# TensorE adds the residual inside the out-projection's accumulation, the second norm reads PSUM, and the preamble is reordered

## The edit

The residual (`res`, the sum of input, bias and norm terms that GpSimd makes) is multiplied by a scaled identity into the PSUM tiles of the out-projection ahead of its own products. The statistics, the centring and the normalising read PSUM; `res` is written by two scalings beside them. The bias row of the fused weights, the folds, the z products and their splits change places in the preamble, a small split of the router's bias moves ahead, three GpSimd instructions (`zsel`, `cwx`, `idf16`) move behind the power, pieces of `EARLY` change places, one split of a down piece moves from the norm to behind the router, and spins go from 7, 12, 3, 8 to 4, 6, 0, 18.

```diff
-EARLY = [gate_piece(0), down_piece(0), gate_piece(1), gate_piece(2), gate_piece(3), down_piece(1), gate_piece(4),
+EARLY = [gate_piece(0), gate_piece(1), down_piece(0), gate_piece(2), gate_piece(3), down_piece(1), gate_piece(4),
          down_piece(2), down_piece(3)]
...
 (GpSimd)
+            g.tensor_scalar(id_big[:], idf[:], 2 * ES, None, ALU.mult).then_inc(s["idb_set"], 1)
             pool.wait_ge(s["ld_rsd"], 16)
...
-            g.memset(cwx[:], 0.0).then_inc(s["cx_const"], 1)
-            g.tensor_copy(idf16[:], idf[:]).then_inc(s["cx_const"], 1)
-            g.tensor_copy(zsel[:]...).then_inc(s["cx_const"], 1)
             pool.wait_ge(s["ve2_set"], 1)
             g.tensor_tensor(rstd2[:], ve2[:], mhalf[:, 0:NT], ALU.pow).then_inc(s["rstd2_set"], 1)
+            g.tensor_scalar(zsel[:]..., 1.0, None, ALU.mult).then_inc(s["cx_const"], 1)
+            g.memset(cwx[:], 0.0).then_inc(s["cx_const"], 1)
+            g.tensor_scalar(idf16[:], idf[:], 1.0, None, ALU.mult).then_inc(s["cx_const"], 1)
...
 (ScalarE)
-            act.wait_ge(s["wz_ps"], 1)
-            act.wait_ge(s["nws_set"], 1)
-            a(wz_h[:], FB[:, 0:P], ACT.Copy, scale=nws[:, 0:1]).then_inc(s["wz_hi"], 1)
             act.wait_ge(s["symb_ps"], 1)
...
             a(val[:, 0, :], VB[:, 0:TH], ACT.Copy, scale=1.0 / KSC).then_inc(s["v_hi"], 1)
+            act.wait_ge(s["wz_ps"], 1)
+            act.wait_ge(s["nws_set"], 1)
+            a(wz_h[:], FB[:, 0:P], ACT.Copy, scale=nws[:, 0:1]).then_inc(s["wz_hi"], 1)
...
-            for i in EARLY[2:5]:
+            for i in EARLY[2:4]:
                 split_hi(i)
...
-            split_hi(EARLY[5])
+            split_hi(EARLY[4])
...
-            split_hi(EARLY[6])
+            split_hi(EARLY[5])
             act.wait_ge(s["lg_ps"], 1)
             a(pr[:], CV[:, 0:NT * E]..., ACT.Sigmoid, scale=1.0 / ES).then_inc(s["pr_set"], 1)
...
             a(pn[:, 0, :], pr[:, 0, :], ACT.Copy, scale=rs[:, 0:1]).then_inc(s["pn_set"], 1)
+            split_hi(EARLY[6])
...
 (VectorE; wz_l and zb move from ahead of the taps to behind tap 1, z_lo from behind tap 2 to behind tap 5,
  win_l and the low half of hnT to ahead of gmat and jbc, rrtr to ahead of the gating)
-            dve.wait_ge(s["base_set"], 1)
+            x2 = [(Y, VB)[t][:, 0:D] for t in range(NT)]
             for t in range(NT):
                 dve.wait_ge(s["o_ps"], t + 1)
-                e.scalar_tensor_tensor(out=res[:, t, :], in0=(Y, VB)[t][:, 0:D], scalar=0.5 / ES, in1=res[:, t, :], op0=ALU.mult,
-                                       op1=ALU.add).then_inc(s["x2_set"], 1)
-            for t in range(NT):
-                dve.wait_ge(s["x2_set"], t + 1)
-                e.bn_stats(st2[:, t, :], res[:, t, :]).then_inc(s["stats2"], 1)
+                e.bn_stats(st2[:, t, :], x2[t]).then_inc(s["stats2"], 1)
...
-            e.tensor_scalar(ve2[:], mv2[:, :, 1], 1e-5, None, ALU.add).then_inc(s["ve2_set"], 1)
-            e.tensor_scalar(h0[:, 1, :], res[:, 1, :], mv2[:, 1, 0:1], None, ALU.subtract).then_inc(s["cen_set"], 1)
+            e.tensor_scalar(ve2[:], mv2[:, :, 1], 1e-5 * (2 * ES) ** 2, None, ALU.add).then_inc(s["ve2_set"], 1)
+            e.tensor_scalar(h0[:, 1, :], x2[1], mv2[:, 1, 0:1], None, ALU.subtract).then_inc(s["cen_set"], 1)
...
-            split_lo(EARLY[1])
+            for t in range(NT):
+                e.tensor_scalar(res[:, t, :], x2[t], 0.5 / ES, None, ALU.mult).then_inc(s["x2_set"], 1)
             dve.wait_ge(s["rstd2_set"], 1)
-            e.tensor_scalar(h0[:, 0, :], res[:, 0, :], mv2[:, 0, 0:1], rstd2[:, 0:1], ALU.subtract, ALU.mult)\
+            e.tensor_scalar(h0[:, 0, :], x2[0], mv2[:, 0, 0:1], rstd2[:, 0:1], ALU.subtract, ALU.mult)\
                 .then_inc(s["t2_set"], 1)
...
-            split_lo(EARLY[2])
+            split_lo(EARLY[1])
             dve.wait_ge(s["pr_set"], 1)
...
+            split_lo(EARLY[2])
             split_lo(EARLY[3])
...
 (TensorE)
-            spin(7, CV)
+            spin(4, CV)
...
-            spin(12, CV)
+            pe.wait_ge(s["hm_set"], NT + 1)
+            pe.wait_ge(s["ld_frow"], 16)
+            mm(MB[:, P:P + DI], one16[:], frow[:], start=True, stop=False)
+            spin(6, CV)
...
             (the hbT x pw fold now stands behind symb_ps, where spin(3, CV) was; the akb fold behind the values;
              the two fuseT folds ahead of the z products instead of behind them)
...
+            pe.wait_ge(s["gate_set"], ML)
+            pe.wait_ge(s["base_set"], 1)
+            pe.wait_ge(s["idb_set"], 1)
+            for t in range(NT):
+                mm((Y, VB)[t][:, 0:D], id_big[:], res[:, t, :], start=True, stop=False)
             pe.wait_ge(s["wo_set"], 1)
-            pe.wait_ge(s["gate_set"], ML)
             for i in range(ML):
                 pe.wait_ge(s["gy_set"], i + 1)
                 for t in range(NT):
                     w = slice(t * P, (t + 1) * P)
-                    last = mm((Y, VB)[t][:, 0:D], gate[:, i, w], wo[:, i, :], start=(i == 0), stop=(i == ML - 1))
+                    last = mm((Y, VB)[t][:, 0:D], gate[:, i, w], wo[:, i, :], start=False, stop=(i == ML - 1))
...
             last.then_inc(s["cols_ps"], 1)
-            spin(8, CV)
+            spin(18, CV)
```

More of the change, by code:

```diff
@@ L216, in build @@
         dum = sb("dum", [P, 1])
+        id_big = sb("id_big", [P, P])
         warm = sb("warm", [P, DI], F16)
@@ L247, in build @@
             "winf_set win_hi win_lo wz_hi wz_lo zb_set sc_hi sc_lo gm_set waf_hi waf_lo wb_hi wb_lo "
-            "ga_out ga_sgn_set ga_abs_set ga_mag_set ga_set dgp_set gb_set col_set wo_set t1_add t1_mul base_set "
+            "ga_out ga_sgn_set ga_abs_set ga_mag_set ga_set dgp_set gb_set col_set wo_set t1_add t1_mul base_set idb_set "
             "val_ps v_hi v_lo symb_ps symb_set tap_set conv_ps s_hi s_lo s_set z_ps z_hi z_lo z_edge gate_ps gate_set y_ps gy_set "
@@ L324, in _ @@
             sp.dma_start(mat[:, NHA:NIN], block_of(mats, NHA, NIN)).then_inc(s["ld_mat"], 16)
+            sp.dma_start(frow[:], frow_d).then_inc(s["ld_frow"], 16)
             sp.dma_start(mat[:, NIN:NFUSE], block_of(mats, NIN, NFUSE)).then_inc(s["ld_in"], 16)
@@ L328, in _ @@
             sp.dma_start(mat[:, NFUSE:NM], block_of(mats, NFUSE, NM)).then_inc(s["ld_fuse"], 16)
-            sp.dma_start(frow[:], frow_d).then_inc(s["ld_frow"], 16)
             sp.dma_start(wmod[:, 2 * D:], block_of(wmod_d, 2 * D, 6 * D)).then_inc(s["ld_wm1"], 16)
@@ L458, in _ @@
             g.tensor_tensor(rsg_l[:], rsg_s[:], rsg_h[:], ALU.subtract).then_inc(s["rsg_lo"], 1)
-            g.memset(cwx[:], 0.0).then_inc(s["cx_const"], 1)
-            g.tensor_copy(idf16[:], idf[:]).then_inc(s["cx_const"], 1)
-            g.tensor_copy(zsel[:].rearrange("p (c i a) -> p c i a", c=8, a=2),
-                          v("sel", 0, 16).rearrange("p (c o a) -> p c o a", c=8, o=1).broadcast_to([P, 8, INTER, 2]))\
-                .then_inc(s["cx_const"], 1)
             pool.wait_ge(s["ve2_set"], 1)
             g.tensor_tensor(rstd2[:], ve2[:], mhalf[:, 0:NT], ALU.pow).then_inc(s["rstd2_set"], 1)
+            g.tensor_scalar(zsel[:].rearrange("p (c i a) -> p c i a", c=8, a=2),
+                            v("sel", 0, 16).rearrange("p (c o a) -> p c o a", c=8, o=1).broadcast_to([P, 8, INTER, 2]),
+                            1.0, None, ALU.mult).then_inc(s["cx_const"], 1)
+            g.memset(cwx[:], 0.0).then_inc(s["cx_const"], 1)
+            g.tensor_scalar(idf16[:], idf[:], 1.0, None, ALU.mult).then_inc(s["cx_const"], 1)
             for i in POOLED:
@@ L540, in _ @@
             split_hi(EARLY[0])
+            act.wait_ge(s["ld_rsd"], 16)
+            a(rrtr[0:32], ebias[0:32], ACT.Copy, scale=ES)
+            a(tmp_e[32:64], ebias[32:64], ACT.Copy, scale=ES).then_inc(s["rr_hi"], 1)
             act.wait_ge(s["tap_set"], KS)
@@ L554, in _ @@
             a(dum[:], v("c"), ACT.Sigmoid)
-            act.wait_ge(s["ld_rsd"], 16)
             a(rsg_h[:], rsg, ACT.Copy, scale=ES).then_inc(s["rsg_hi"], 1)
-            a(rrtr[0:32], ebias[0:32], ACT.Copy, scale=ES)
-            a(tmp_e[32:64], ebias[32:64], ACT.Copy, scale=ES).then_inc(s["rr_hi"], 1)
             a(sdw[:], sdf, ACT.Copy, scale=YS).then_inc(s["sdw_set"], 1)
             split_hi(EARLY[1])
-            for i in EARLY[2:5]:
+            for i in EARLY[2:4]:
                 split_hi(i)
@@ L694, in _ @@
                 e.tensor_scalar(winf[:, w], m("in_wT")[:, w], v("norm_w"), ES, ALU.mult, ALU.mult).then_inc(s["winf_set"], 1)
-            dve.wait_ge(s["fold1_ps"], 1)
+            dve.wait_ge(s["win_hi"], 1)
+            e.tensor_tensor(win_l[:, DI:], winf[:, DI:], win_h[:, DI:], ALU.subtract).then_inc(s["win_lo"], 1)
+            dve.wait_ge(s["hnT_hi"], 1)
+            e.tensor_tensor(hnT[:, 1, :], TB[:, 0:TH], hnT[:, 0, :], ALU.subtract).then_inc(s["hnT_lo"], 1)
+            dve.wait_ge(s["fold1_ps"], 2)
             dve.wait_ge(s["gz_set"], 1)
@@ L701, in _ @@
                 .then_inc(s["gm_set"], 1)
```

(37 more changed lines are left out.)

## What the kernel has to compute

```python
mod = (silu(c) @ wmod).reshape(4, 6, 1, -1)          # sa, ca, ga, sb, cb, gb per batch row; ga, gb kept at least 0.25 from 0
h = layernorm(x) * (1 + ca) + sa
x = x + ga * attn(h)                                  # attn(h) = h + out_w(gate * fuse(cat(a, b))): rmsnorm, in-projection,
                                                      # two depthwise convolutions, projections of 256 channels
h = layernorm(x) * (1 + cb) + sb
x = x + gb * ffn(h)                                   # 160 experts of 64 channels, sigmoid router, top 8, and a shared expert
```

## Where the time went without the edit

| what | value |
|---|---|
| median of 3 runs | 97.49 us (97.35 to 100.17) |
| the profiled execution: its time, and the span of its slowest core | 97.16 us, 95.4 us |
| spans of the cores 0 to 7 | 94.1, 94.8, 95.4, 93.2, 93.2, 93.6, 92.7, 93.8 us |
| granted clock of the cores 0 to 7 | 0.978, 1.000, 0.982, then 1.000 for the others |
| busy on core 2 | PE 88.2, DVE 78.2, ACT 65.0, POOL 20.9 us |

### Profiler output for the unedited kernel

The page is one execution under the profiler, slowest core; times in us unless marked ns, Lnnn a source line. Parts: engine busy times, 40 slices in busy tenths (PEclk is TensorE's granted clock), DMA queues, the critical chain, the costliest instruction groups (busy, mean ns, idle before and its releaser), DMA issues.

```text
span 95.4 us, 1852 instructions; the slowest of 8 cores (92.7 to 95.4 us)
## 1 busy us (share of the span) xinstructions
PE 88.2 (92%) x665; PEld 71.7 (75%) x665; DVE 78.2 (82%) x143; ACT 65.0 (68%) x120; POOL 20.9 (22%) x52
## 2 busy tenths in 40 slices
PE   5999999998659998999999999999999999998980
PEld 3589756887545956877889888888988888886760
DVE  4537999997978699988999995996989699969531
ACT  2457594699996879899984949969687886040410
POOL 5192958992985000000000000000000000000000
PEclk9999999999966999999999999999999999999999
DMA  1578999999999999707913949999866482640001
GB/s 54 145 200 234 362 306 316 335 297 328 338 328 297 330 318 333 290 3 189 417 60 144 392 136 356 287 249 326 309 227 220 155 232 95 218 187 0 0 3 55
DMA packets 7403, 21.63 MB, mean 227 GB/s; under 512 B 1049, under 2 KB 2146, under 8 KB 7394
## 3 DMA queue, kind: packets, MB, share of 16 engines
q1 hardware_dynamic: 7234, 21.38, 69.4%
q10 hardware_dynamic: 160, 0.14, 0.4%
HBM read 21.25 MB, written 0.26 MB: 226 GB/s over the span
## 4 chain that ended last, share of the span: by engine, by line
PE 69%; DVE 15%; issue 6%; POOL 5%; ACT 2%; POOLq 0%; DVEq 0%
PE bank L1091 16%; PE bank L875 13%; PE bank L877 12%; PE bank L876 12%; DVE g_l L837 1%; DVE s_all L825 1%; DVE s_all L829 1%; PE bank L1038 1%; DVE wg L638 1%; PE spread L977 1%; PE spread L882 1%; ACT g_h L606 1%; PE spread L1132 1%; PE spread L981 1%; PE spread L984 1%
## 5 line engine op out<-in xcount | busy, mean ns | idle before, releaser
L590 ACT ACTIVATE s_all<-bank 128x512 f32<-128x512 f32 x40 | 23.0, 599 | 7.4 <-PE bank L877 6.5
L875 PE MATMUL bank<-x_h,wg 128*128 128x256 f16 x80 | 21.9, 273 | 0.0
L877 PE MATMUL bank<-x_l,wg 128*128 128x256 f16 x80 | 21.8, 273 | 0.0
L876 PE MATMUL bank<-x_h,wg 128*128 128x256 f16 x80 | 21.8, 273 | 0.0
L829 DVE TENSOR_TENSOR s_all<-s_all,c_all 128x1024 f32<-128x1024 f32 x16 | 19.5, 1219 | 0.8 <-DMA c_all<-combine 0.8
L1091 PE MATMUL bank<-s_all,wd 128*128 128x256 f32 x80 | 18.9, 379 | 0.0
L837 DVE SCALAR_TENSOR_TENSOR g_l<-s_all,g_h 128x1024 f16<-128x1024 f32 x10 | 12.2, 1224 | 5.3 <-ACT g_h L606 5.2
L1091 PEld LDWEIGHTS bank<-s_all,wd 128*128 128x128 f32 x80 | 14.5, 190 | 1.7
L606 ACT ACTIVATE g_h<-s_all 128x1024 f16<-128x1024 f32 x10 | 10.5, 1051 | 7.2 <-DVE s_all L829 7.2
L875 PE MATMUL bank<-g_h,wd_h 128*128 128x256 f16 (+1 forms) x40 | 10.5, 267 | 0.6 <-DVE g_l L837 0.6
L638 DVE SCALAR_TENSOR_TENSOR wg<-wg 128x1024 f16<-128x1024 f32 x9 | 11.0, 1218 | 0.0
(11 more groups left out here) (290 smaller groups left out, 140.9 us busy)
## 6 DMA issues: line engine op xcount, KB each, us to landing
c_all<-combine SPq DMA_DIRECT2D x16, 512.0 KB, 5.4
wg<-w_dram SPq DMA_DIRECT2D x10, 512.0 KB, 6.7
wd<-w_dram SPq DMA_DIRECT2D x10, 512.0 KB, 6.5
s_all<-mats_dram SPq DMA_DIRECT2D x1, 513.0 KB, 5.8
s_all<-mats_dram SPq DMA_DIRECT2D x2, 256.0 KB, 6.4
rsd<-rsgT_dram SPq DMA_DIRECT2D x1, 288.0 KB, 9.2
s_all<-wmod_dram SPq DMA_DIRECT2D x1, 256.0 KB, 6.5
c_all<-outT_dram SPq DMA_DIRECT2D x1, 192.0 KB, 6.6
```

Of the source, the lines that this page charges most:

```text
L590: a(s_slot(quad, duo % 2 * 2 * T, 2 * T), U[duo % URING][:], ACT.Silu, scale=1.0 / ES).then_inc(s["s_done"], 1)
L875: mm(dst, lh, rh, start=start, stop=False)
L876: mm(dst, ll, rh, start=False, stop=False)
L877: return mm(dst, lh, rl, start=False, stop=stop)
```

## A guess before measuring

TensorE runs without a gap from about 38 to 87 us, so an earlier start of that stretch counts. Gains of 0.7 (norm), 0.3 (preamble) and 0.3 (clock) sum to 1.3 us: 96.2 us, 80% between 95.1 and 97.3 us.

## Measured

The edit cost 2.5% of the run time.

| what | before | changed |
|---|---|---|
| median of four runs each | 97.47 us (97.35 to 100.17) | 99.89 us (99.51 to 100.13) |
| ratio changed to before | | 1.025 [1.0196, 1.0304] |
| spans of the cores 0 to 7, profiled execution | 94.1, 94.8, 95.4, 93.2, 93.2, 93.6, 92.7, 93.8 us | 92.6, 97.7, 93.2, 96.7, 96.8, 95.7, 94.4, 93.2 us |

A forecast was written before the change was run, and what follows sets the result against it.

The forecast's parts named there:

- The preamble's term: Preamble: bias row's 0.62 us leaves the queue, values start 0.2 us sooner, akb fold adds 0.5 us; 0.3 us net gain.
- The norm: Second norm, out-projection to transposes: residual addition gone (0.40 us), epsilon addition shorter (0.57 us); transposes start 1.0 us earlier.
- How much of it arrives: At TensorE's second spread: 0.68 us split now precedes the first weighting, so about 0.7 of 1.0 to 1.5 us arrives.
- The clock in the norm: Norm: 18 spins cover TensorE's wait, so cores whose clock fell to 0.6 keep full clock; 0.3 us on the slowest.
- The rival: ScalarE's high split delays up-projection banks, late split the first weighting; TensorE loses its gain: 97.4 us; no separate chance given.

## Review

### Why the prediction was wrong

It said 96.2 us, faster; the kernel took 99.89 us, 2.5% slower than before.

- **Main cause of the outcome.** In the reordered preamble, with its early spins cut from 7 and 12 to 4 and 6, TensorE stays at half rate far into the preamble on about every second core, or falls back to it. In the profiled execution six spins took 1.46 us on the five cores that began the convolution last and 0.83 us on the other three, the granted clock of the slowest core was 0.50 from 9.8 to 17.1 us, and it began the convolution 5.1 us after core 0. Over all executions 17 of 32 cores, and 33 of 56 on a second chip, ended above 95.5 us, and one such core among eight sets the time. The loss needs both the cut and the new order. With both spins put back and nothing else, the kernel took 96.52 us, 0.984 [0.9705, 0.9975] of the time before; with the first spins alone back at 7 it was 0.993 [0.9846, 1.0014], against 1.0218 [1.0129, 1.0308] for the changed kernel on the same chip. Each of these two ratios rests on two executions; the medians of all, 98.7 and 99.57 us beside 98.13 us of before, go the same way but leave part of the loss. With the same cut of the spins in the old preamble, and the new norm, it was 0.9878 [0.9758, 0.9999]. The second spins alone back at 12 gave 1.0117 [1.0013, 1.0222], which is not apart from the changed kernel.
- **The step that failed.** The preamble's term: "the bias row's 0.62 us leaves the queue behind the values and the values start 0.2 us sooner, but the akb fold of 0.5 us comes in: 0.3 us net". It counted instructions at short duration and didn't ask whether they would stay short, and the cut of the preamble's spins from 22 to 10 has no term in the sum at all. In place of a gain of 0.3 us the runs showed a loss of 1.4 to 4.9 us on five of the eight profiled cores: they began the convolution at 17.64 to 21.07 us, where the median core of before began it at 16.2 us. The rate was priced for the norm alone, where the profile before had its dip. On the three cores that kept their rate the convolution began at 15.50 to 16.55 us, so that 0.3 us would fit; but with the early spins at 7 and 12 the median core began it at 16.66 us in the new order and at 16.29 us in the old, which has three spins more, so the gain of the order itself is not shown.
- **The wait for frow**, up to 1.82 us, had no term either. It isn't the cause by itself: with frow loaded early and no wait for it left, the kernel was still 1.0164 [1.0053, 1.0275] of before. Whether it adds to the loss is not shown, as this interval and that of the changed kernel overlap.
- **The norm was priced well.** From the out-projection to the first transpose 4.42 us became 3.51 us (core 3 before, 22.50 to 26.92 us; core 1 after, 27.39 to 30.90 us): 0.91 us where 1.0 was said. VectorE's epsilon addition took 0.17 us instead of 0.74 us once GpSimd's cast was behind it. Before, the addition ended where the cast did (25.69 and 25.66 us on core 2). The Trainium skill, page "Trainium Architecture — The Big Picture", section "What this means for kernel authors", says of VectorE and GpSimd that their shared port pair is an exclusive lock and not a split of bandwidth; the trace agrees in these two ends.
- **The moved casts became longer.** GpSimd's zsel took 1.04 us before and 2.77 us now. The edit also turned it from a copy into a `tensor_scalar`; the small idf16, rewritten in the same way, went from 0.29 to 1.07 us, while the memset that moved with them stayed at 0.3 us. So the new form is the likely reason, and not VectorE's work beside it; no run isolates it. It stands behind the power, so the transposes don't wait for it.
- **How much of it arrives.** From the out-projection to the second spread (the second product of `c` and `zsel`) 13.63 us became 13.10 us (core 3 before, core 0 after): 0.53 us where 0.7 was said. TensorE now waits 0.92 us for the first weighting instead of 0.32 us, since the 0.69 us split stands ahead of it. From the start of the convolution to the end the median core took 77.0 us before and 76.7 us after, so 0.3 us of it reach the end.
- **The clock in the norm.** The sum had 0.3 us for it. Before, core 2 was granted 0.72 of full speed from 25 to 31 us and took 78.9 us from the convolution to the end, 1.9 us above the median core; after the change none of the eight fell there. This term came true and was too small for that core; the preamble's loss hid it.
- **The norm's part as a whole.** With the old preamble and the new norm the kernel took 96.55 us beside 97.61 us, ratio 0.9881 [0.9754, 1.0009], so a gain of about 1 us is likely, and just not beyond the interval.
- **The rival** named for a slower time, ScalarE's and VectorE's late splits taking back all of the gain ahead of the experts, is not what happened: from the convolution to the end the eight cores took 76.6 to 77.7 us, against 77.0 to 78.9 us before. A core that begins early can give some of it back, though: on the second chip one began the convolution at 15.93 us and took 79.5 us from there, with 5.0 us of VectorE's time spent waiting for loads of `c_all`.
- **What stays open.** Why a core falls to half rate, or doesn't leave it, is not shown. Waits in the first 12 us are an obvious candidate, but they don't sort the cores: one kept its short matmuls over 2.11 us, one was at half rate all along with no wait shown, and one, in the kernel with the bias row and both spins back, fell at about 12 us with no wait shown in the 2.5 us before, while the cores that had waited up to 1.17 us did not. That kernel's median was 99.95 us with 6 of 32 cores late, but all six lie in three of four executions and the fourth, the only one that could enter a ratio, took 96.47 us, so it doesn't show a loss either. Which part of the new order is needed for the loss was not tested. The kernel with both spins back and the changed kernel ran on different chips; each has the kernel before beside it on its own.

The Trainium skill, page "TensorE: Matmul & The Clock Gate", section "Part 1: The HAM clock gate", says that the throttled state is the default, that activity releases it, and that the point of release differs from run to run of one kernel. The trace agrees: the first twelve spins took 2.74 us on every core, and in the changed kernel the cores 2 and 7 had short ones from 4.5 us (four in 0.61 us), while the cores 3 and 4 still had products of 0.43 us at 16 us that take 0.28 us at full rate.

### What to carry to other kernels

Filler matmuls ahead of the first real work are part of the schedule: before they are cut or a wait is put among them, look at the duration of one fixed group (here the six spins) on every core, since the time is that of the slowest of eight. Count cores as well as the median, and count them for the kernel before on the same chip too. A product moved up to fill a gap brings its load's wait with it and puts that wait ahead of all that follows on its engine. And a gain of 1 us in one stage can't be seen if another stage's luck is worth 4 us: price the rate of the whole kernel, not only of the stretch where the profile before shows a dip.

### What the runs showed of the hardware

- The row of the granted clock can be blind to half rate. Core 3 of the changed kernel is given as 1.000 throughout, yet its six spins took 1.46 us against 0.83 us on core 0 and its convolution began 4.0 us later than there. The dip is recorded where a core falls to half (core 1), not where it stayed there from the start (cores 3 and 4, given as 1.000). Durations of a fixed group of matmuls tell both.
- A core can keep its short matmuls over a wait of 2.11 us (seven spins ahead of it), and another can lose them at about 12 us with no wait shown since 8.7 us; the outcome differs between cores of one execution that run the same instructions.
- Three more spins of 128x256 at the start moved the cores above 95.5 us from 33 of 56 to 25 of 96 on one chip, where the kernel before had 40 of 136; above 96.5 us from 24 of 56 to 14 of 96, with 9 of 136 before.
- Twelve spins behind the wait brought all eight profiled cores to full rate by 15.5 us, but took 2.63 to 2.74 us on seven of them instead of 1.48 us, so fillers run at half rate cost twice their time.
- GpSimd wrote the same 128x1024 f16 tile from f32 in 1.04 us as a copy and in 2.77 us as a `tensor_scalar` by 1.0, and a 128x128 tile in 0.29 and 1.07 us. The neighbouring work differed too, so this is seen and not isolated.
